# Gated delta rule on eight cores: clamp by a running minimum and a select, half of a level left out, new issue lists

**Profiler page.** One profiled execution on the slowest core, in us unless ns is written; L12 is line 12 of the kernel. 1 busy time (PEld: TensorE's weight loads), 2 busy tenths in 40 slices (PEclk: granted clock), 3 DMA queues, 4 the chain that ended last, 5 costly groups with the idle time before them and its releaser, 6 DMA issues. The chain is left out here.

```text
span 1082.4 us, 30651 instructions; the slowest of 8 cores (1072.9 to 1082.4 us)
## 1 busy us (share of the span) xinstructions
PE 924.7 (85%) x9550; PEld 723.9 (67%) x9550; DVE 797.5 (74%) x1849; ACT 758.7 (70%) x1496; POOL 496.9 (46%) x435
## 2 busy tenths in 40 slices
PE   5835779898989898999999898989898989786488
PEld 4633648686868686868686777777777776664366
DVE  2536988888988888888888888888888887632231
ACT  1344877888888788878887979797979797442231
POOL 5022554554545464646455555555555555220011
PEclk7558798999999999999989999999999999886789
DMA  5023332423232323232323232323232322200330
GB/s 164 1 54 95 67 66 62 84 62 82 64 82 64 81 64 82 62 83 58 87 56 88 58 88 58 87 52 94 51 94 48 98 25 62 22 14 7 99 124 11
DMA packets 233856, 72.97 MB, mean 67 GB/s; under 512 B 180809, under 2 KB 223049, under 8 KB 231652
## 3 DMA queue, kind: packets, MB, share of 16 engines
q1 hardware_dynamic: 233700, 71.02, 28.1%
HBM read 49.36 MB, written 21.63 MB: 66 GB/s over the span
## 5 line engine op out<-in xcount | busy, mean ns | idle before, releaser
L690 PE MATMUL pp<-hT,wq 128*128 128x512 f32 (+1 forms) x448 | 196.3, 574 | 0.7 <-DVE gb L1198 0.5
L1387 POOL TENSOR_TENSOR XI<-XF,XI 128x512 f16<-128x512 f32 x96 | 125.2, 1305 | 155.4 <-ACT XI L989 155.4
L1359 POOL TENSOR_TENSOR gb<-gb,col 128x1024 f32<-128x1024 f32 x32 | 86.0, 2708 | 162.5 <-ACT eg L942 162.5
L1147 DVE SCALAR_TENSOR_TENSOR vT<-raw_v,cw,vT 128x1024 f32<-128x1024 f32 x96 | 143.5, 1496 | 0.6 <-issue 0.3
L690 PEld LDWEIGHTS pp<-hT,wq 128*128 128x128 f32 x448 | 80.3, 193 | 66.2 <-issue 64.9
L806 PE MATMUL bk<-S,kT 128*128 128x256 f32 x224 | 77.5, 429 | 45.2 <-DVE S L1246 39.3
L1028 ACT ACTIVATE yl<-bk,slc 128x128 f32<-128x128 f32 x224 | 69.8, 365 | 57.2 <-PE bk L826 54.3
L1253 DVE SCALAR_TENSOR_TENSOR S<-S,egl,bk 128x128 f32<-128x128 f32 x192 | 57.8, 342 | 67.6 <-PE bk L835 67.6
L1367 POOL TENSOR_TENSOR N<-gb,N 128x512 f16<-128x512 f32 x64 | 74.2, 1161 | 71.0 <-ACT N L974 70.0
L756 PEld LDWEIGHTS pp<-T,N 128*128 128x128 f16 x2304 | 81.9, 99 | 26.6 <-issue 18.9
L756 PE MATMUL pp<-T,N 128*128 128x64 f16 x2304 | 85.8, 195 | 16.0 <-DMA T<-block_inverses 14.6
(11 more groups left out here) (223 smaller groups left out, 2243.2 us busy)
## 6 DMA issues: line engine op xcount, KB each, us to landing
gb<-gate_rows SPq DMA_DIRECT2D x16, 1024.0 KB, 5.2
n_rows<-gb SPq DMA_DIRECT2D x64, 256.0 KB, 2.7
wq<-in_wqkv SPq DMA_DIRECT2D x16, 512.0 KB, 3.2
block_inverses<-WH SPq DMA_DIRECT2D x32, 128.0 KB, 2.2
wz<-in_wz SPq DMA_DIRECT2D x16, 256.0 KB, 3.6
wo<-in_wo SPq DMA_DIRECT2D x16, 256.0 KB, 3.2
NB<-n_rows SPq DMA_DIRECT2D x16, 128.0 KB, 3.0
T<-block_inverses SPq DMA_DIRECT2D x128, 16.0 KB, 2.6
```

What stands on the lines that cost most here:

```text
L690: last = mm(ps[:, 0:at.stop - at.start], wq[n % 2][:, kt, co:co + HD], hT[:, kt, at], start=(kt == 0), stop=(kt == KT - 1))
L1147: v.scalar_tensor_tensor(x, raw[t][:, k:k + x.shape[1]], w, x, ALU.mult, ALU.add).then_inc(s_conv[t], 1)
L1359: g_.tensor_tensor(gb[:, us, :], gb[:, us, :], col[n % 3][:, 0, us].unsqueeze(2).to_broadcast([P, GU, P]), ALU.subtract).then_inc(s_diff, 1)
L1387: g_.tensor_tensor(blocks(XI[l - 1], size, 0, 1, 0), XF[l - 1][:].rearrange("p u (q e) -> p u q e", e=size), blocks(XI[l - 1], size, 0, 0, ...
```

**Old kernel.**

| what | value |
|---|---|
| time before, median of 3 | 1085.68 us (1084.26 to 1091.16) |
| the profiled execution | 1083.95 us; span of its slowest core 1082.4 us |
| busy over the span: PE, DVE, ACT, POOL | 85%, 74%, 70%, 46% |
| ScalarE table loads from 400 to 742 us (1283 ns each) | 12 at L932, 6 at L941, 6 at L951 |
| DVE conv step, 128x1024, 400 to 742 us: vT and kT | 1465 ns and 1282 ns, mean |
| one vT step at 598.85 us, while POOL's diff ran (597.37 us, 5.64 us for two) | 2.40 us |

**Reference program.**

```
g = cumsum(g, within a chunk)                       # g <= 0, so the sums fall
decay = where(tril, exp(g[..., :, None] - g[..., None, :]), 0)
M = where(stril, (k_beta @ k.T) * decay, 0)
T = solve_triangular(eye + M, eye, lower=True)      # one inverse per chunk
v_c = T @ v_beta;  k_cumdecay = T @ (k_beta * exp(g))
for each chunk:                                     # state S
    v_new = v_i - k_cumdecay_i @ S
    out_i = (q_i * exp(g_i)) @ S + ((q_i @ k_i.T) * decay_i) @ v_new
    S = S * exp(g_last) + (k_i * exp(g_last - g_i)).T @ v_new
```

**Patch.** The sums of g, transposed to rows before the loop, are no longer copied but scanned with a running minimum, transposed back and copied into the columns. In the loop, GpSimd's subtraction is followed by an affine select that puts -1e30 where the matrix is masked; the two Relus, the mask step on DVE and the Exp of `dq` go, and attention (a new step A) reads its decay from `gb`. The gates' Exp reads a small copy of the last sums (a new step, last). At level 2, T's product, its eviction and its low half take 32 of 64 columns a unit. All five lists and the banks are new; in ScalarE's list gates and both decays stand with no Silu between them.

```diff
+T_PAIRS = (4, 1)
 "pe":
-  "Bb.1@3 X.1.0@2 Bc.1@3 Bc.7@4 X.1.1@2 Ba.2@3 S@1 Bb.2@3 R.1@1 R.0@1 Bc.2@3 M.1.0@2 Ba.3@3 Bb.3@3 K.0@1 "
...
-  "M.3.0@2 Bc.6@3 P.q.0@0 Ba.7@3 M.3.1@2 P.k.1@0 P.k.0@0 Bb.0@2 P.v0.1@1 P.v0.0@1 Bb.7@3 Bc.0@2 Ba.1@2 Z@3",
+  "Bb.2@3 R.1@1 X.1.1@2 Bc.2@3 M.1.0@2 R.0@1 Ba.3@3 Bc.7@4 K.0@1 K.1@1 Bb.3@3 KK.1@1 X.2.0@2 KK.0@1 Bc.3@3 "
...
+  "P.k.0@0 Bb.0@2 P.v0.0@1 Bc.0@2 Bb.7@3 P.v1.1@1 Ba.1@2 Bb.1@2 Y@4 Bc.1@2 P.v0.1@1 Ba.2@2 X.1.0@1 S@0 Z@3",
 "act":
-  "X.3.1@2 M.3.0@2 P.q.0@0 Ba.7@3 M.3.1@2 Bc.6@3 P.k.1@0 D@1 P.k.0@0 Bb.0@2 P.v0.1@1 silu.q@0 P.v0.0@1 "
-  "gates@0 silu.k@0 Bb.1@2 Bb.7@3 Z@3 X.1.0@1 decay.0@0 Bb.2@2 decayq@0 decay.1@0 M.1.0@1 Bc.7@3 X.1.1@1 "
...
+  "P.k.0@1 Bb.0@3 D@2 Ba.7@4 P.v0.0@2 P.v1.1@2 Bb.1@3 silu.k@1 silu.q@1 P.v0.1@2 gates@1 Bb.7@4 X.1.0@2 "
+  "decay.0@1 decay.1@1 Bb.2@3 Z@4 X.1.1@2 M.1.0@2 K.0@1 K.1@1 Bb.3@3 silu.v0@2 X.2.0@2 Bc.7@4 KK.0@1 KK.1@1 "
...
 # PE, level M, T's half
-  cols = slice(u * 64, (u + 1) * 64)
+  cols = slice(u * 64, u * 64 + (T_PAIRS[l - 1] * size if half == 0 else 64))
 # ACT: decay
-  nc.scalar.activation(gb[:, us, :], gb[:, us, :], ACT.Relu, scale=-1.0).then_inc(s_relu, 1)
-  act.wait_ge(s_relu, NG * n + g + 1)
-  nc.scalar.activation(gb[:, us, :], gb[:, us, :], ACT.Exp, scale=-1.0).then_inc(s_dec, 1)
-elif kind == "decayq":
-  act.wait_ge(s_ownd, n + 1)
-  nc.scalar.activation(dq[:], dq[:], ACT.Exp).then_inc(s_decq, 1)
+  nc.scalar.activation(gb[:, us, :], gb[:, us, :], ACT.Exp).then_inc(s_dec, 1)
 # DVE
-elif kind == "mask":
...
-  for u in range(ATT0, UNITS):
-      last = v.scalar_tensor_tensor(dq[:, u - ATT0, :], gb[:, u, :], col[n % 3][:, 0, u:u + 1],
-                                    causal[:], ALU.subtract, ALU.min)
+elif kind == "last":
+  dve.wait_ge(ld_gb, 16 * (n + 1))
+  after(dve, s_gates, n)
+  v.tensor_copy(last_sum[:], gb[:, :, CH - 1]).then_inc(s_last, 1)
...
+elif kind == "A":
+  ps, _ = content(n, ("KK", ATT0 // 4))
+  dve.wait_ge(s_dec, NG * (n + 1))
...
+  v.tensor_tensor(pairs(att[n % 3][:]), kq.unsqueeze(2).to_broadcast([P, OWN_CH, RATIO, P]),
+                  pairs(gb[:, ATT0:, :]), ALU.mult).then_inc(s_att, 1)
 # DVE, before the loop
-  v.tensor_copy(rows[:, q, :], (ta, tb)[q][:, 0:P]).then_inc(s_rowsv, 1)
+  v.tensor_tensor_scan(rows[:, q, :], (ta, tb)[q][:, 0:P], zeros[:], 0.0, ALU.min, ALU.min).then_inc(s_rowsv, 1)
...
 # POOL: diff
   g_.tensor_tensor(gb[:, us, :], gb[:, us, :], col[n % 3][:, 0, us].unsqueeze(2).to_broadcast([P, GU, P]),
-                   ALU.subtract).then_inc(s_diff, 1)
+                   ALU.subtract).then_inc(s_sub, 1)
+  pool.wait_ge(s_sub, NG * n + g + 1)
+  g_.affine_select(out=gb[:, us, :], in_=gb[:, us, :], compare_op=ALU.is_ge, fill=FAR, base=0,
+                   pattern=[[0, GU], [1, P]], channel_multiplier=-1).then_inc(s_diff, 1)
```

More of the change, by code:

```diff
@@ L76 @@
     "pe":
[4 rows of a table removed]
[4 rows of a table added]
     "act":
[4 rows of a table removed]
[4 rows of a table added]
     "dve":
[5 rows of a table removed]
[5 rows of a table added]
     "pool":
-        "KK.1@1 KK.2@1 lower.0@2 KK.3@1 X.2.1@2 X.3.0@2 lower.1@2 X.3.1@2 zero.1@1 zero.0@1 diff.0@0 diff.1@0 "
-        "X.1.0@1 S@0 X.1.1@1 Bc.6@3 KK.0@0 X.2.0@1 Bc.7@3",
+        "KK.3@2 Bc.6@4 zero.1@2 diff.0@1 diff.1@1 X.1.0@2 S@1 X.1.1@2 X.2.0@2 KK.0@1 KK.1@1 KK.2@1 Bc.7@4 X.2.1@2 "
+        "X.3.0@2 lower.0@2 lower.1@2 X.3.1@2 zero.0@1",
     "sp":
-        "TL.0@3 TL.1@3 weights@1 N.1@2 N.2@2 N.0@2 N.3@2 NB@2 wz@4 rows@1 T.0@2 wo@4 T.1@2",
+        "T.1@2 TL.0@2 TL.1@2 N.1@1 N.2@1 wo@4 N.0@1 N.3@1 NB@1 weights@0 rows@0 wz@3 T.0@1",
 }
 BANK_OF = (
-    "P.k.0:2 P.k.1:1 P.q.0:2 P.v0.0:0 P.v0.1:1 P.v1.0:2 P.v1.1:0 S:2 R.0:2 K.0:1 R.1:0 K.1:0 V.0:2 V.1:1 "
-    "V.2:0 V.3:2 KK.0:2 KK.1:0 KK.2:1 KK.3:0 X.1.0:0 X.1.1:1 X.2.0:2 X.2.1:1 X.3.0:0 X.3.1:1 Z:1 O:1 Y:2"
+    "P.k.0:0 P.k.1:2 P.q.0:1 P.v0.0:1 P.v0.1:0 P.v1.0:0 P.v1.1:2 S:2 R.0:0 K.0:2 R.1:1 K.1:0 V.0:1 V.1:0 "
+    "V.2:0 V.3:1 KK.0:0 KK.1:2 KK.2:2 KK.3:1 X.1.0:1 X.1.1:2 X.2.0:1 X.2.1:2 X.3.0:2 X.3.1:1 Z:0 O:2 Y:1"
 )
-LATER = {("gates",): ("decay", 0), ("mask",): ("S",)}
+LATER = {}
 def key(word):
@@ L277, in build @@
         W = sb_mid("W", [P, BS * BS])
-        causal = sb_mid("causal", [P, P])
+        zeros = sb_mid("zeros", [P, P])
         lmask = sb_mid("lmask", [P, LV, 64], mybir.dt.uint8)
@@ L310, in build @@
         s_rowsd = sem("rows_stored")
+        s_back = sem("rows_transposed_back")
+        s_cols = sem("columns_copied")
         with ExitStack() as c1:
@@ L386, in _ @@
                 g_.memset(expo[:], -0.5)
-                g_.memset(causal[:], 0.0).then_inc(s_set, 1)
+                g_.memset(zeros[:], 0.0)
                 g_.memset(W[:], 0.0).then_inc(s_set, 1)
-                pool.wait_ge(s_set, 2)
-                g_.affine_select(out=causal[:], in_=causal[:], compare_op=ALU.is_ge, fill=FAR, base=0,
-                                 pattern=[[1, P]], channel_multiplier=-1)
+                pool.wait_ge(s_set, 1)
                 g_.memset(square(W, 0, (BS + 1, BS)), 1.0)
@@ L440, in build @@
         s_gates = sem("gates_exp")
-        s_ownd = sem("own_diff_ready")
+        s_last = sem("last_sums_copied")
         s_diff = sem("diff_ready")
-        s_relu = sem("diff_clamped")
+        s_sub = sem("sums_subtracted")
         s_dec = sem("decay_ready")
-        s_decq = sem("own_decay_ready")
         s_col = sem("col_steps")
@@ L510, in build @@
             gb = sb2("gb", [P, UNITS, P])
-            dq = sb2("dq", [P, UNITS - ATT0, P])
+            last_sum = sb2("last_sum", [P, UNITS])
             T32 = sb2("T", [P, UNITS, P])
@@ L598, in store_gates @@
                     sp.wait_ge(s_beta, 1)
+                    sp.wait_ge(s_cols, ROWS)
                     for z in range(2):
@@ L783, in product @@
                             for u in range(GU):
-                                cols = slice(u * 64, (u + 1) * 64)
+                                cols = slice(u * 64, u * 64 + (T_PAIRS[l - 1] * size if half == 0 else 64))
                                 flags = dict(start=(k == 0 and u == 0), stop=(k == 2 and u == GU - 1))
                                 if half == 0:
-                                    last = mm(ta[:, cols], TT16[:, t, g * GU + u, :], blocks(xi, size, 0, z, 0)[:, u],
+                                    last = mm(ta[:, cols], TT16[:, t, g * GU + u, :], blocks(xi, size, 0, z, 0)[:, u, 0:T_PAIRS[l - 1]],
                                               **flags)
@@ L892, in gate_sums @@
                                             ident).then_inc(s_rows, 1)
+                    for q in range(ROWS):
+                        pe.wait_ge(s_rowsv, q + 1)
+                        nc.tensor.transpose((ta, tb)[q][:, 0:P], rows[:, q, :], ident).then_inc(s_back, 1)
                 gate_products()
@@ L936, in step @@
                     elif kind == "gates":
-                        act.wait_ge(ld_gb, 16 * (n + 1))
+                        act.wait_ge(s_last, n + 1)
                         act.wait_ge(ld_col[n % 3], 16 * (n // 3 + 1))
                         after(act, s_o, OWN_CH * (n - 3))
-                        nc.scalar.activation(egl[n % 4][:], gb[:, :, CH - 1], ACT.Exp)
+                        nc.scalar.activation(egl[n % 4][:], last_sum[:], ACT.Exp)
                         nc.scalar.activation(eg[n % 4][:], col[n % 3][:, 0, :], ACT.Exp).then_inc(s_gates, 1)
@@ L997, in step @@
                         if l < LV:
-                            for i, (ps, t) in enumerate(((ta, T16), (tb, TT16))):
+                            for i, (ps, t, at) in enumerate(((ta, T16, slice(0, T_PAIRS[l - 1])),
+                                                             (tb, TT16, slice(0, 64 // size)))):
                                 act.wait_ge(s_tfull[g], T_HIGH * n + 2 * (l - 1) + i + 1)
-                                nc.scalar.activation(blocks(t, size, g, 0, i), split(ps), ACT.Copy,
+                                nc.scalar.activation(blocks(t, size, g, 0, i)[:, :, at], split(ps)[:, :, at], ACT.Copy,
                                                      scale=1.0 / C_X).then_inc(s_tev[g], 1)
@@ L1148, in step @@
                                                ALU.add).then_inc(s_conv[t], 1)
-                    elif kind == "mask":
+                    elif kind == "last":
                         dve.wait_ge(ld_gb, 16 * (n + 1))
-                        dve.wait_ge(ld_col[n % 3], 16 * (n // 3 + 1))
-                        after(dve, s_att, n)
-                        for u in range(ATT0, UNITS):
-                            last = v.scalar_tensor_tensor(dq[:, u - ATT0, :], gb[:, u, :], col[n % 3][:, 0, u:u + 1],
-                                                          causal[:], ALU.subtract, ALU.min)
-                        last.then_inc(s_ownd, 1)
+                        after(dve, s_gates, n)
+                        v.tensor_copy(last_sum[:], gb[:, :, CH - 1]).then_inc(s_last, 1)
```

(29 more changed lines are left out.)

**Forecast.** The loop, bound by TensorE, sets the time: with idle time falling from 4.3 to about 2.5 us, some 2 us a head over 16 heads gives 32 us, less 2 us ahead of the loop: 1056 us, 1034 to 1082 in 8 of 10.

**After the run.** Faster: a run takes 3.3% less time than it did.

The changed kernel took 1052.09 us (median) against 1086.30 us before: 0.967 of the time, 95% interval 0.964 to 0.971. The forecast was 1056 us.

What follows compares the result with a forecast made beforehand.

Steps and rivals of the forecast that it cites:

- TensorE's idle time and its own work are the limit: Loop: TensorE, busy 52.3 of 57 us, is fullest; at most its 4.3 us idle a head and own work can be won.
- some 5.5 us: ScalarE, per head: two Relus of 1.05 us, the Exp of dq and two of four 1.28 us table loads go.
- the wait for the first state copy goes: TensorE's list: Bb.7 and P.v1.1, over 1 us, now separate Bc.0 and Ba.1, which waited 2.7 us nine times in 500 us.
- a new wait of about 1 us: TensorE's list: Ba.1 and Bb.1 become neighbours, so a wait for R of about 1 us.
- DVE gets about 1.5 us a head free and its waits shorten: DVE: four mask steps of 0.34 us and half a level-2 step go, less one small copy; waits should shorten.
- the way to a slower kernel: Selects slow DVE, KK's decay comes later, a misplaced wait costs over 1.5 us a head: about 1100 us; slower 0.10.
- the period: Loop: (848.1 - 65.2) / 15 = 52.2 us a head, expected to fall by some 2 us.
- The select: GpSimd: two selects added, estimated at the subtraction's 2.8 us each; GpSimd, 57% busy, has room.
- 2 us for the scan and the transposes: Ahead of the loop: the scan and transposes take 2 us off the 32 us gained over 16 heads.
- The half level: TensorE, level 2: half the columns of 48 short products go, perhaps 0.4 us a head.

**Why the prediction was right in its number, and which steps of it failed.**

**The main cause.** TensorE sets the pace. Ba, Bb and Bc are its three products for a chunk of the recurrence; Bc.0 makes a head's first state, which DVE copies, and Ba.1 is the first product that reads the copy. Between state copies a head is TensorE's work at full clock, plus its idle time, plus what it loses where its clock is at the lower of two levels (granted 0.50, 1.2 instead of 2.4 GHz). In the changed kernel TensorE was busy for 48.5 us in heads without such a fall of the clock and for 49.8 us in heads with one, so a fall cost 1.3 us. The clock fell 9 to 11 times in nine heads before and 4 to 6 times after, on the eight cores. So of the 2.3 us by which a head of these nine became shorter, about 1 us came from idle time (4.26 to 3.33 us on the slowest cores), 0.7 to 1 us from the clock, and the rest, 0.3 to 0.6 us, from less work; the last two are estimates from these numbers. The idle time and the clock changed because the recurrence's first steps were put apart in TensorE's list: with Ba.1 put right behind Bc.0 again, and nothing else undone, the kernel took 1083.3 us, so 31 of the 34 us hang on that place.

**But the place paid only with the removed work, and the removed work only with the place, in the orders that were tried.** The old lists with the new work took 1140.2 us; the new lists with the old work of ScalarE and DVE put back took 1144.5 us; the kernel before with Ba.1 alone set apart took 1089.0 us; both together take 1052.1 us, and with neither it was 1086.3 us. The two halves do not add up: these lists fit one set of lengths. In the kernel before, setting Ba.1 apart did raise the clock as far as the whole change does (4 or 5 falls in nine heads), but TensorE's idle time grew from 4.26 to 4.81 us a head, as it waited for the state copy and for yl all the same.

**Right, but for the clock: TensorE's idle time and its own work are the limit.** ScalarE lost 47.8 us of busy time in nine heads, 5.3 us a head as forecast (some 5.5 us), and that by itself gained little: with all of it gone and only Ba.1 put back, the kernel took 1083.3 us.

**Right: the wait for the first state copy goes, and R (what DVE makes of Ba's product for Bb) costs a new wait of about 1 us.** Waits for the copy went from 24.2 to 3.7 us in 500 us. Ba.1 and Bb.1 as neighbours brought a wait of 1.13 us (the trace at 741.41 us). But waits for R came at other chunks as well, 23.2 us in 25 waits where there had been 7.8 us in 9. So TensorE's idle time fell only to 3.3 us a head; the forecast had 2.5 us.

**Wrong: that DVE gets about 1.5 us a head free and its waits shorten.** DVE's busy time in nine heads was 422.8 us before and 426.0 us after. The mask steps went, but six conv steps of v a head rose from 1465 to 1876 ns, 2.5 us, beside the longer work of GpSimd. The forecast had named this only as the way to a slower kernel. That way is real: with the new work under the old lists the conv steps of k ahead of the state copy took 2526 ns, and the time was 1140.2 us. The new lists let GpSimd start behind the copy.

**Missing: the clock.** The forecast took TensorE's busy time as fixed but for 0.4 us of short products. The clock was 0.97 before and 0.99 after on the slowest cores, which gave nearly as much as the idle time. So two errors met: 0.9 us too much was expected from waits (1.8 forecast, 0.93 measured), and 0.7 to 1 us a head from the clock was not in the sum. That 2 us a head came out, with 2.06 us measured over 15 heads, is luck in this step.

**Mis-sized, without effect: the period.** It was read as 52.2 us from the first to the last load of gate sums, and the loads get further ahead of the state copies, from 93 us in the first head to 117 us in the last. Between state copies a head took 53.8 us over all 15 and 54.65 us in the middle. The select was estimated at 2.8 us and took 1.84 us. The forecast took off 2 us for the scan and the transposes ahead of the loop, for which no run shows a cost: the first state copy started at 158.5 us against 158.3 us on the slowest cores, and at 154.6 against 157.8 us as the median of the eight.

**The half level** was right: 0.4 us a head forecast for TensorE; with T's product of level 2 on all 64 columns a unit again the kernel took 1058.75 us, 6.7 us more, 0.4 us a head.

**Open:** whether some other order of the old work could reach 1052 us; one hand-made order, with the state copy, Ba.1 and Bb.1 moved on three engines, took 1176.1 us, as y (what ScalarE makes of Bb's product for the output) came late for Bc.7 instead. Also open is by what the place of Ba.1 acts on the clock.

**What to carry to other kernels.**

Where one engine works its list in order and is nearly full, read a change from that engine's idle time and its clock, and look for the wait that comes once in each turn: here the work that stands between a producer and its consumer in the list decided, and the saving on other engines counted only as far as it let that work stand there. When work and lists change together, measure each under the other's terms before crediting either one: here each alone lost 5%. When an operation moves to GpSimd, ask which DVE steps will run beside it, and let it start behind the step for which the full engine waits.

**What the runs showed of the hardware.**

**DVE beside GpSimd.** A conv step of 128x1024 with both inputs in SBUF took 1.28 us by itself. Where GpSimd's subtraction or select ran beside it, the steps of v took 1.67 us on the mean in the kernel before and 2.41 us in the changed kernel, and those of k 2.53 us with the new work under the old lists; single steps took up to 2.9 us. The subtraction took 1.89 us at its quickest and 2.7 to 2.9 us where it met the conv steps of k. DVE's products for gb, which read one input from PSUM, did not meet the subtraction or the select from 400 to 742 us; in the kernel before 18 of them met some other two-input operation of GpSimd there and took 342 ns on the mean, and 73 met none and took 343 ns. The Trainium skill says this in "SBUF — State Buffer", section "Who interferes with whom": a DVE instruction with two SBUF inputs contends with a GpSimd instruction that reads SBUF, one with at most one does not, outside the performance modes that use two ports. The traces agree by the numbers above.

**TensorE's clock.** In the kernel before, the granted clock fell once a head behind step S, whose 20 matmuls (sums of squares) have one column each, and some 9 us behind the wait for the state copy. Two stretches of that kernel (length; busy time of PE, PEld, DVE, ACT and POOL; granted clock, DMA share, GB/s):

```profile
602.50:606.00 3.50, 3.50 (x49) 3.38 (x48) 3.49 (x7) 3.41 (x4) 2.61 (x2) 1.00 0.02 5
606.10:609.40 3.30, 3.30 (x15) 3.04 (x15) 1.52 (x3) 2.14 (x5) 2.73 (x1) 0.50 0.20 43
```

In the first TensorE counts as busy all the time, part of it with S; in the second the clock is at half. In the kernel before with four 128x256 matmuls among those of S, at 1099.3 us, the clock of nine heads was 0.99 at an unchanged wait, and none of the falls that were left came behind S. With six such matmuls in the wait instead, and S as it was, at 1081.7 us, the clock fell 5 to 9 times in nine heads instead of 9 to 11. In the changed kernel with Ba.1 put back behind Bc.0, and so with the wait, it fell 8 to 12 times, and the clock was 0.96. So both the wait and S have a part, and a busy row alone does not tell that the clock will hold. The place of Ba.1 goes with the clock in both kernels: set apart from Bc.0 alone in the kernel before it gave 4 or 5 falls, and in the changed kernel there are 4 to 6. A shorter idle time was not the reason there: it had grown to 4.81 us a head. By what the place acts was not told apart.

**More idle time, often a lower clock.** In four runs TensorE was idle for 6.2 to 6.9 us a head, at a clock of 0.89 to 0.94: the new work under the old lists, the same with GpSimd released later, the new lists with the old work, and the old work with its start reordered on three engines. What the clock lacked there is 3.5 to 6.8 us of a head's 58 to 61 us. A fall (3.4 us at half clock, so that it lacks 1.7 us) cost 1.3 us in the changed kernel; by that some 3 to 5 us a head were lost, an estimate. Below that the idle time alone did not order the clock: it was 0.97 with 1.68 us idle a head, 0.99 with 4.1 us.
